# A scan layer's readout reordered and norms joined with the products on either side of them

### Which function is being tuned?

```python
x = x + _L0_xattn_ref(_layernorm(x), ctx, mask, ...)
x = x + _L0_attn_ref(_layernorm(x), ...)
x = x + _L0_ffn_ref(_layernorm(x), ...)
x = x + _L1_xattn_ref(_layernorm(x), ctx, ctx, ...)
x = x + _L1_attn_ref(_layernorm(x), ...)      # the scan layer
x = x + _L1_ffn_ref(_layernorm(x), ...)
x = x + _L2_xattn_ref(_layernorm(x), ctx, ...)
x = x + _L2_attn_ref(_layernorm(x), ...)
x = x + _L2_ffn_ref(_layernorm(x), ...)
x = x + _L3_xattn_ref(_layernorm(x), ctx, ctx, ...)
x = x + _L3_attn_ref(_layernorm(x), ...)
x = x + _L3_ffn_ref(_layernorm(x), ...)

# end of the scan layer, after the recurrence over the 64 steps gave the states Y:
Q = (u @ Q_W.T).reshape(b, s, H, HD, 2) * sel_C
y = jnp.sum(Q * Y, -1).reshape(b, s, DI)
yg = y.transpose(0, 2, 1).reshape(b, G, DI // G, s)
mu, var = jnp.mean(yg, (2, 3), keepdims=True), jnp.var(yg, (2, 3), keepdims=True)
yg = (yg - mu) * jax.lax.rsqrt(var + 1e-05)
y = (yg.reshape(b, DI, s) * gn_w[None, :, None] + gn_b[None, :, None]).transpose(0, 2, 1)
y = y * jax.nn.silu(z)
y = y + D * u
return residual + y @ out_W.T
```

### What does the change do?

In `L1_outputs` the spreads of chunks 2 to 7 stand between the last three units of filler products, the gate products stand beside the group norm, VectorE finishes each chunk (scale, gate, skip) before the next, and the output product takes chunks as they become ready; the residual add, the moments and the norm of the following layer stand in the same block, so `L1_ffn` has no norm of its own and sends its first expert's weights with the gate scores. At the four cross attentions `norm_then_features` joins norm and query product in one block, by halves of 256 tokens. Where a self attention follows in layers 0, 2 and 3, the cross attention's output product, the norm and the query and key products become one `tokens_then_features`, which the kernel had already; the weights of the self attention lie where those of the cross attention lay, and in layer 3 in the ring. The transposed halves alternate between four banks in the joined norm blocks.

```diff
@@ -458,7 +458,7 @@
             if c % 2 == 0:
                 act.wait_ge(*self.turned.at(2 * half + c // 2 + 1))
             act.activation(m.yT[:, c, 256 * half:256 * half + 256],
-                           m.ps[:, self.banks[c // 2], (c % 2) * 256:(c % 2) * 256 + 256], ACT.Identity,
+                           m.ps[:, self.banks[(2 * half + c // 2) % len(self.banks)], (c % 2) * 256:(c % 2) * 256 + 256], ACT.Identity,
                            bias=0.0 if self.bias is None else self.bias[:, c:c + 1],
                            scale=1.0 if self.scale is None else self.scale[:, c:c + 1]).then_inc(*self.taken.up())
...
@@ -599,6 +601,51 @@
                     feats.take(dve, q)
+def norm_then_features(m, norm, outs, ahead=None, on_pool=None):
+    step_s = m.sig("norm_step")
+    feats = HalfFeatures(m, outs, norm, (6, 7, 0, 1), share=True)
+    with m.block() as block:
+        send(block, ahead)
+        @block.tensor
+        def _(pe):
+            norm.turn(pe, 0)
+            norm.turn(pe, 1)
+            for q in range(2 * feats.G):
+                feats.product_of(pe, q)
+        @block.scalar
+        def _(act):
+            norm.take(act, 0)
+            norm.take(act, 1)
+            for q in range(2 * feats.G):
+                feats.take(act, q)
+        @block.gpsimd
+        def _(pool):
+            norm.roots(pool)
+            if on_pool:
+                on_pool(pool)
+        @block.vector
+        def _(dve):
+            step = Chain(dve, step_s)
+            for t in range(2):
+                norm.moments(dve, step, t)
+            norm.factors(dve, step, 0)
+            for t in range(2, T):
+                norm.moments(dve, step, t)
+            norm.scaled(dve, 0)
+            norm.factors(dve, step, 1)
+            norm.scaled(dve, 1)
+            for q in range(2 * feats.G):
+                feats.take(dve, q)
 def add_into(m, dst, a, b):
     with m.block() as block:
...
@@ -1282,42 +1330,36 @@
         def slots_cleared(pool):
             pool.wait_ge(*filled.at(SLOT_ROWS // P * 16))
-        normalise(m, m.y, m.x, 1e-5, dstT=m.yT, ahead=(
-            vectors, (w[:], d["L0_xattn_Wq"]), (b[:, 0, :], d["L0_xattn_bq"]), (b[:, 1, :], d["L0_xattn_bk"]),
-            (bv[:], d["L0_xattn_bv"].partition_broadcast(P)), (bo[:], d["L0_xattn_bo"].partition_broadcast(P))))
-        linear_features(m, [(qT, None, w, m.yT, b[:, 0, :], ACT.Identity)], sent=vectors,
-                        ahead=first_loads(m, wkb, wvb, ctxT, d["L0_xattn_Wk"], d["L0_xattn_Wv"]), on_pool=clear_slots)
+        norm_then_features(m, HalfNorm(m, m.x, m.y, 1e-5, banks=(4, 5, 2, 3)), [(qT, w, b[:, 0, :], ACT.Identity, vectors)], ahead=[
+            (vectors, (w[:], d["L0_xattn_Wq"]), (b[:, 0, :], d["L0_xattn_bq"]), (b[:, 1, :], d["L0_xattn_bk"]),
+             (bv[:], d["L0_xattn_bv"].partition_broadcast(P)), (bo[:], d["L0_xattn_bo"].partition_broadcast(P))),
+            *first_loads(m, wkb, wvb, ctxT, d["L0_xattn_Wk"], d["L0_xattn_Wv"])], on_pool=clear_slots)
         cross_attention(m, oT, qT, 32, 32 ** -0.5, wkb, wvb, ctxT, b[:, 1, :], bv[:],
                         mask=d["mask"], ahead=(out_sent, (w[:], d["L0_xattn_Wo"])))
-        linear_tokens(m, m.x, oT, None, w, C, bo[:], m.x, sent=out_sent, on_pool=slots_cleared)
-def L0_attn(m):
-    d = m.d
-    q_sent, v_sent, out_sent = m.sig("Wq_and_masks_sent"), m.sig("Wv_sent"), m.sig("Wo_sent")
-    with m.local(qT=[P, C, N], kT=[P, C, N], w=[P, C, D], w2=[P, C, D], w3=[P, C, D],
-                 bound=[P, S]) as (qT, kT, w, w2, w3, bound):
-        normalise(m, m.y, m.x, 1e-5, dstT=m.yT, ahead=(q_sent, (w[:], d["L0_attn_w_q"]), (bound[:], d["causal"])))
-        linear_features(m, [(qT, None, w, m.yT, None, ACT.Identity),
-                            (kT, d["L0_attn_w_k"], w2, m.yT, None, ACT.Identity)], sent=q_sent,
-                        ahead=(v_sent, (w3[:], d["L0_attn_w_v"])))
-        attention(m, m.x, qT, kT, w3, w, v_sent, out_sent, 32 ** -0.5, clip=100.0, bound=bound[:], custom=True,
+        kT, wv = ctxT[:, 0], ctxT[:, 1]
+        tokens_then_features(m, m.x, oT, w, C, bo[:], m.x, out_sent, HalfNorm(m, m.x, m.y, 1e-5),
+                             [(qT, wkb, None, ACT.Identity, qk_sent), (kT, wvb, None, ACT.Identity, qk_sent)],
+                             ahead=[(qk_sent, (wkb[:], d["L0_attn_w_q"]), (wvb[:], d["L0_attn_w_k"]), (bound[:], d["causal"])),
+                                    (v_sent, (wv, d["L0_attn_w_v"]))], on_pool=slots_cleared)
+        attention(m, m.x, qT, kT, wv, w, v_sent, out_sent, 32 ** -0.5, clip=100.0, bound=bound[:], custom=True,
                   ahead=(out_sent, (w[:], d["L0_attn_w_proj"])))
-def L3_xattn(m):
+def L3_xattn(m, chunks, bo):
     d = m.d
     vectors, out_sent = m.sig("vectors_and_Wq"), m.sig("Wo_sent")
-    with m.local(qT=[P, C, N], oT=[P, C, N], w=[P, C, D], bv=[P, D], bo=[P, D], b=[P, 2, C],
-                 wkb=[P, C, D], wvb=[P, C, D], ctxT=[P, 2, C, SK]) as (qT, oT, w, bv, bo, b, wkb, wvb, ctxT):
-        normalise(m, m.y, m.x, 1e-5, dstT=m.yT, ahead=(
-            vectors, (w[:], d["L3_xattn_Wq"]), (b[:, 0, :], d["L3_xattn_bq"]), (b[:, 1, :], d["L3_xattn_bk"]),
-            (bv[:], d["L3_xattn_bv"].partition_broadcast(P)), (bo[:], d["L3_xattn_bo"].partition_broadcast(P))))
-        linear_features(m, [(qT, None, w, m.yT, b[:, 0, :], ACT.Identity)], sent=vectors,
-                        ahead=first_loads(m, wkb, wvb, ctxT, d["L3_xattn_Wk"], d["L3_xattn_Wv"]))
+    slots = lambda i, count: chunks.slots[:, i:i + count, :].rearrange("p i n -> p (i n)")
+    oT, w, qT, wkb, wvb = (slots(i, 1).rearrange("p (k n) -> p k n", k=C) for i in range(5))
+    ctxT = slots(5, 2).rearrange("p (b k n) -> p b k n", b=2, k=C)
+    with m.local(bv=[P, D], b=[P, 2, C]) as (bv, b):
+        norm_then_features(m, HalfNorm(m, m.x, m.y, 1e-5, banks=(4, 5, 2, 3)), [(qT, w, b[:, 0, :], ACT.Identity, vectors)], ahead=[
+            (vectors, (w, d["L3_xattn_Wq"]), (b[:, 0, :], d["L3_xattn_bq"]), (b[:, 1, :], d["L3_xattn_bk"]),
+             (bv[:], d["L3_xattn_bv"].partition_broadcast(P)), (bo[:], d["L3_xattn_bo"].partition_broadcast(P))),
+            *first_loads(m, wkb, wvb, ctxT, d["L3_xattn_Wk"], d["L3_xattn_Wv"])])
         cross_attention(m, oT, qT, 32, 32 ** -0.5, wkb, wvb, ctxT, b[:, 1, :], bv[:],
-                        ahead=(out_sent, (w[:], d["L3_xattn_Wo"])))
-        linear_tokens(m, m.x, oT, None, w, C, bo[:], m.x, sent=out_sent)
+                        ahead=(out_sent, (w, d["L3_xattn_Wo"])), inside=slots(7, 9))
+    return oT, w, out_sent
 def gate_scores(m, weights, srcT, E, brow=None, sent=None, ahead=None):
...
-        normalise(m, n, m.x, 1e-5, again=1e-5, once=z, dstT=m.yT, scale=cols[:, 0, 0, :], bias=cols[:, 0, 1, :], vectors=q_sent,
-                  ahead=(q_sent, *small[0][0:4], (bound[:], d["strided"]), (wq, d[names[0]("wq")])))
-        linear_features(m, [(q, None, wq, m.yT, cols[:, 0, 2, :], ACT.Identity),
-                            (k, d[names[0]("wk")], wk, m.yT, cols[:, 0, 3, :], ACT.Identity)], sent=q_sent,
-                        ahead=[(v_sent, (wv[:], d[names[0]("wv")]), *small[0][6:9]), (small_sent[0], *small[0][4:6], small[0][9]),
-                               (small_sent[1], *small[1][0:6], small[1][9])])
+        tokens_then_features(
+            m, m.x, m.yT, wo, C, xattn_bv[:], m.x, xattn_sent,
+            HalfNorm(m, m.x, n, 1e-5, cols[:, 0, 0, :], cols[:, 0, 1, :], vectors=q_sent, again=1e-5, once=z),
+            [(q, wq, cols[:, 0, 2, :], ACT.Identity, q_sent), (k, wk, cols[:, 0, 3, :], ACT.Identity, q_sent)],
+            ahead=[(q_sent, *small[0][0:4], (bound[:], d["strided"]), (wq, d[names[0]("wq")]), (wk, d[names[0]("wk")])),
+                   (v_sent, (wv[:], d[names[0]("wv")]), *small[0][6:9]), (small_sent[0], *small[0][4:6], small[0][9]),
+                   (small_sent[1], *small[1][0:6], small[1][9])])
         for i in range(2):
...
@@ -1848,26 +1891,23 @@
                 dve.tensor_copy(dst[:, t, :], m.ps[:, t, :])
-def L1_ffn(m):
+def L1_ffn(m, gw, gb, before, vectors):
     d, E = m.d, 4
     s = m.sig
-    vectors, first_sent = s("gate_vectors"), s("first_expert_sent")
+    first_sent = s("first_expert_sent")
     w1_landed, w2_landed = s("e1_landed"), s("e2_landed")
     first, second, var_ready, rooted = s("e_first"), s("e_second"), s("e_var"), s("e_rstd")
     hidden, normed, turned, relued, step_s = s("e_hidden_normed"), s("e_normed"), s("e_turned"), s("e_relu"), s("e_step")
-    with m.local(w=[P, T, E], gw=[P, C, E], gb=[1, E], before=[P, E, E], w1=[P, C, D], w2=[P, C, D], h=[P, T, D],
+    with m.local(w=[P, T, E], w1=[P, C, D], w2=[P, C, D], h=[P, T, D],
                  o=[P, T, D], hT=[P, C, N], b1=[P, E, D], b2=[P, E, D], g1=[P, E, C], be1=[P, E, C], g2=[P, E, D],
-                 be2=[P, E, D]) as (w, gw, gb, before, w1, w2, h, o, hT, b1, b2, g1, be1, g2, be2):
-        normalise(m, m.y, m.x, 1e-5, dstT=m.yT, ahead=[
```

(158 more changed lines are left out.)

12 lines of the change are left out of this document (6 added, 6 removed).

### Where does the old version spend its time?

The page is one execution under the profiler, slowest core; times in us unless marked ns, Lnnn a source line. Parts: engine busy times, 40 slices in busy tenths (PEclk is TensorE's granted clock), DMA queues, the critical chain, the costliest instruction groups (busy, mean ns, idle before and its releaser), DMA issues. The chain is left out here.

```text
span 3819.2 us, 41257 instructions
## 1 busy us (share of the span) xinstructions
PE 3208.4 (84%) x16601; PEld 1506.9 (39%) x16601; DVE 1203.9 (32%) x2487; ACT 681.9 (18%) x1213; POOL 110.5 (3%) x142
## 2 busy tenths in 40 slices
PE   8997889994899799679778989698998798666666
PEld 3443443432444444234336665333444473111111
DVE  3555320002344579625323130412444411000000
ACT  2432101010233231100002121011443121000000
POOL 0000010001000000000000000000000100000000
PEclk9998889997899899879889999799998899878887
DMA  3100079995111212121422120593000316999998
GB/s 132 42 30 20 27 318 409 421 421 207 55 44 44 69 39 66 50 78 44 156 109 100 42 100 6 229 420 138 23 33 1 147 77 284 420 420 419 420 420 369
DMA packets 102708, 654.02 MB, mean 171 GB/s; under 512 B 18850, under 2 KB 28066, under 8 KB 39586
## 3 DMA queue, kind: packets, MB, share of 16 engines
q1 hardware_dynamic: 98402, 638.31, 41.5%
q0 software_dynamic: 4160, 13.63, 1.0%
HBM read 642.40 MB, written 9.50 MB: 171 GB/s over the span
## 5 line engine op out<-in xcount | busy, mean ns | idle before, releaser
L723 PE MATMUL banks<-wvb,ctxT 128*128 128x512 f32 x768 | 346.6, 596 | 0.0
L719 PE MATMUL banks<-ctxT,wkb 128*128 128x512 f32 x512 | 233.7, 601 | 4.8 <-PEq L141 4.8
L2611 PE MATMUL banks<-ring,h 128*32 128x512 f32 x1024 | 166.6, 763 | 74.2 <-DMA ring<-in_L_ffn_w 50.0
L2599 PE MATMUL banks<-ring,mine 128*32 128x512 f32 x1024 | 160.2, 694 | 72.3 <-DMA ring<-in_L_ffn_w 70.9
L723 PEld LDWEIGHTS banks<-wvb,ctxT 128*128 128x128 f32 x768 | 139.2, 190 | 162.5 <-issue 153.6
L1589 PE MATMUL banks<-ring,xT 128*64 128x512 f32 x736 | 165.2, 602 | 14.4 <-DMA ring<-in_L_ffn_Wu 6.6
L941 DVE COPY prT<-banks 128x512 f32<-128x512 f32 x160 | 109.6, 685 | 130.3 <-PE banks L793 128.8
L2700 DVE COPY mine<-mT 128x32 f32<-128x32 f32 x31 | 5.6, 181 | 448.0 <-PE banks L2599 448.0
L494 PE MATMUL banks<-normed_features,wa 128*128 128x256 f32 x640 | 139.9, 379 | 0.7 <-ACT normed_features L460 0.7
L719 PEld LDWEIGHTS banks<-ctxT,wkb 128*128 128x128 f32 x512 | 93.8, 192 | 114.2 <-issue 102.9
L841 ACT ACTIVATE pr<-pr,col 128x512 f32<-128x512 f32 x160 | 114.7, 717 | 118.9 <-DVE col L915 118.9
(11 more groups left out here) (552 smaller groups left out, 4352.4 us busy)
## 6 DMA issues: line engine op xcount, KB each, us to landing
ring<-in_L_ffn_w SPq DMA_DIRECT2D x256, 1024.0 KB, 26.8
ring<-in_L_ffn_Wd SPq DMA_DIRECT2D x24, 2048.0 KB, 23.9
ring<-in_L_ffn_Wg SPq DMA_DIRECT2D x23, 2048.0 KB, 19.0
ring<-in_L_ffn_Wu SPq DMA_DIRECT2D x23, 2048.0 KB, 21.6
wa<-in_L_ffn_W SPq DMA_DIRECT2D x32, 1024.0 KB, 12.4
wb<-in_L_ffn_W SPq DMA_DIRECT2D x32, 1024.0 KB, 10.2
ctxT<-in_ctxT SPq DMA_DIRECT2D x24, 1024.0 KB, 4.8
extra<-in_ctx SPq DMA_DIRECT2D x8, 1024.0 KB, 6.7
```

The lines of the kernel that those rows point to most:

```text
L719: ins = pe.matmul(ps[:, u % 2, :], wkb[:, k, u * P:(u + 1) * P], (extraT if knorm else ctxT[:, par])[:, k, :], start=(k == 0), stop=(k == ...
L723: ins = pe.matmul(ps[:, u % 2, :], ctxT[:, par, k, r * P:(r + 1) * P], wvb[:, k, :], start=(k == 0), stop=(k == C - 1))
L2599: ins = pe.matmul(ps[B4 * q:B4 * q + B4, 0, :], mine[:, e % 2, k, :], w[:, q * 512:(q + 1) * 512], start=(k == 0), stop=(k == C - 1))
L2611: ins = pe.matmul(ps[B4 * q:B4 * q + B4, 2, :], h[:, Q * n + q, :], w[:, q * D:(q + 1) * D], start=(n == 0), stop=(n == Q - 1))
```

### What were the times without the change?

| | |
|---|---|
| median of 3 runs | 3821.13 us (3818.62 to 3824.01) |
| profiled execution, its own time | 3821.04 us |
| its span | 3819.2 us |
| granted TensorE clock, mean | 0.909 of full |
| busy: PE (TensorE) | 3208.4 us, 84% |
| busy: DVE (VectorE) | 1203.9 us, 32% |
| busy: ACT (ScalarE) | 681.9 us, 18% |
| HBM read, over the span | 171 GB/s on average, about 420 GB/s in the last layer |

### What was expected?

The prediction took chains of dependent work across blocks, not one engine, to bound the kernel. Its terms, 37 + 27 + 12 - 2 = 74 us saved, gave 3747 us, 8 in 10 between 3727 and 3767.

### Faster or slower?

The edit saved 1.9% of the run time.

The changed kernel takes 3751.31 us (median; 3748.13 to 3756.46) against 3822.57 us for the kernel before on the same chip: a ratio of 0.9814, 95% interval 0.9801 to 0.9827, 71 us less. The profiled execution took 3748.13 us, its span is 3746.2 us against 3819.2.

A forecast was written before the change was run, and what follows sets the result against it.

The forecast's parts named there:

- the readout: Scan layer's readout, up to the gate of the following layer: starts near 1628 instead of 1669.0, 37 us saved.
- the three joins: Output product, norm and next features joined: lose most of an 11.4 us gap without products, 9 us each, 27 saved.
- the four norms: Four norms joined with one feature product: hide about 3 us of theirs each, 12 us saved.
- expert weights sent later: Waits for expert weights that the change sends later: take perhaps 2 us back.
- a cold TensorE: Allowance in the scan layer's readout for a colder TensorE: 4 us, already taken off the 37 saved.
- half of it, 15: Scan layer's readout: the output product, 29.8 us, is half done under the scaling of 19 us.
- the second mean would wait for the gate products: Readout: gate products run until about 1591 us, the second mean waits for them, scaling starts near 1594 instead of 1608.9.
- the way in which the time was to end slower: Lower clock staying through three joined stretches of some 41 us: 123 us lost against 76 won, about 3868; slower 0.02.
- the last layer only shifts: Last layer: bound by its weight stream, so it only shifts.

### Why was the prediction right?

The main cause of the outcome, 71 us less, is that work which waited for the end of a block now runs beside it, at the scan layer's readout and at the joins alike. Three runs that each took one part back show it: the readout costs 33 us when put back alone (3783.98 us against 3751.31), the three joins of output product, norm and query and key products 33 us (3784.72), the four joined norms 11 us (3761.86). Together that is 77 us by the medians, against 71 for all at once; the rest lies within the spread of the runs.

- The prediction gave the readout 37 us, the three joins 27, the four norms 12, and 2 back for expert weights sent later: 74 in all. The traces and runs show 30.8, 33.6, about 11 and 0.6. That the total came out so close is luck: two terms were off by some 6 us each, in opposite directions.
- The readout was mis-sized by 6 us. The prediction let the gate of the expert layer start at 1628 on the time scale of the kernel before, and took 4 us off the gain for a cold TensorE; the gate started at 1638.2. The scaling began at 1599.2 instead of 1594, because the spreads, now between the fillers, take 5.8 us of TensorE (three times 1.92), so that the gate products start at 1568.1, 4.6 us later than the prediction's times leave room for. The scaling then took 20.6 us instead of 19. TensorE still had 11.3 us of output product to run after the scaling, where half of it, 15, had been counted. The rest of the next norm, 7.1 us behind the product, had not been counted at all. A chunk of the product takes 3.7 us of TensorE (29.3 by 8) and VectorE delivers one in 2.6 (20.6 by 8), so TensorE bounds the product nearly from its first chunk; the trace shows one short wait, for the last chunk, where a weight load starts after 0.75 us instead of the usual 0.24. The 4 us allowed for a cold TensorE were too many: the gate products, as many records at the full clock, take 27.9 us, the output product 29.3.
- That the second mean would wait for the gate products was right. The group norm starts 15.9 us earlier, the scaling only 9.7: 4.6 us are lost by the second mean, and 1.6 that were not in the prediction at the root, where ScalarE now loads a table while VectorE waits. With the spreads and the means put back among the gate products, the stage takes 9.5 us longer. With the product held until all chunks are ready it takes 18.7 us longer.
- The joins were forecast at 9 us each for the gap without products. Layers 2 and 3 gave 9.4 and 9.7. Layer 0 gave 14.5, at a mean granted clock of 0.84 of full before and of 1.00 after; the prediction counted gaps and left out the clock. Some 2.5 us of this are chance: layer 0's output product takes 13.97 us in the changed kernel's trace and 16.0 to 17.0 in the six other traces, joined or not, and in the four others with this join the stretch takes 46.5 to 47.5 us, not 44.5, at a granted clock of 0.94 to 0.96. In layer 2 chance went the other way: 15.67 us for the output product here, 13.97 in the four others with the join. Of the three stretches' 32 us, 21 are idle time and 11 are shorter work of TensorE. It is the opposite of the way in which the time was to end slower, that the lower clock stays through the joined stretches.
- The norms were forecast at 3 us each. They are unequal: with them taken apart layer 0 loses 4.0 us, and the timelines of before and after give 1.1, 1.7 and 1.6 in layers 1, 2 and 3, so the traces account for 8.4 of the 11. In layer 1 the query product waits 1.21 us for a vector sent in the same group as its weights.
- That the last layer only shifts was right: from its last norm to the end it takes 628.9 us before and 629.9 after. The wait for the expert weights sent later was forecast at 2 us; TensorE now stands idle for 7.04 us there, where the last load to land is one of those, against 6.44 before; from the gate to the first expert's products it is 16.3 us (1618.51 to 1634.85) against 15.7, so 0.6 us was lost.
- Not in the prediction: the experts of layer 0 gave back 3.5 of 22.4 us. There the work came earlier in another order: a slot of the weight ring becomes free sooner, so a 2 MB weight load goes out 1.34 us ahead of the first expert's tokens instead of 1.4 us behind them, and TensorE waits 9.37 us for the tokens instead of 1.75. Five kernels with the join in layer 0 show this, two without it do not; a kernel that holds the weight load back was not tried.

### What carries over to other kernels?

Where blocks follow each other, read the idle time of the engine that bounds them from the last product of one to the first of the next; that gap, less what the data really needs, is what a join is worth, and each join could be priced and taken out by itself. Where a chain of VectorE feeds products chunk by chunk, compare the times of a chunk on both engines: the slower one sets the end, and what it has left after the last chunk, with the tail behind it, has to be in the sum. Moving a step earlier pays only up to the next wait, here the mean behind the gate products (4.6 of 15.9 us lost) and the table load ahead of the root (1.6), and it can turn the order of two transfers further on.

### What did the runs show of the hardware?

In layer 0 a gap cost twice. TensorE idles 6.30 us ahead of the norm's transposes; the 16 transposes then take 4.40 us and the 64 records of query and key products behind them 29.75. With the gap closed the transposes take 2.08 us and the same products, in halves, 28.4; all five traces with this join agree, and the one other trace without it shows 6.28, 4.41 and 29.97.

The clock after a gap is not a fixed price. After 3.19 us of idle time the keys' products of the first cross attention took 16.78 us (granted clock 0.80 from 35.9 to 50.0 us); in the kernel with the norms taken apart they followed 3.44 us of idle time and took 13.97 us, at 1.00. The same code varies as much: in four kernels that are the same up to that place, layer 0's output product took 13.97, 16.20, 16.30 and 17.00 us. So the 2.8 us can't be given to either kernel, and a difference of that size in one trace should not be given to a change. The Trainium skill's page "TensorE: Matmul & The Clock Gate", in "Part 1: The HAM clock gate", says of a kernel's start that the number of slow matmuls varies from run to run; these traces show the like inside a kernel.

A float32 product of 128x128 by 128x512 is two matmul records in these traces, 64 for the 32 products of the output product, and it takes 29.3 us for all, 0.92 us each.
